# The second attention's maxima placed by columns plus a constant, and where the ring's two turnings stand

## The chip, the core and the metric

The kernel runs on one core of a Trainium2 chip. The time is that of the device, in microseconds (us), for one execution of the whole program; shorter is better. TensorE (PE in the profile) multiplies and writes PSUM, VectorE (DVE) reduces, ScalarE (ACT) takes exponentials and copies, GpSimd (POOL) prepares weights, and SyncE (SP) issues most DMAs.

## What is computed

The input is (4, 1024, 256), float32. Two blocks follow each other, each `x + layernorm(block(layernorm(x)))`:

```python
# block 1: 16 heads of 16, rope, no mask
attn = einsum('bhqd,bhkd->bhqk', q, k) * scaling
out = einsum('bhqk,bhkd->bhqd', softmax(attn), v)      # then @ out_w.T + out_b
# block 2: the same attention with a causal mask, then a gated FFN that it modulates
mod = 0.1 * tanh(attn @ A)
gate = silu(h @ W_in.T + mod * (h @ A) @ B)
out = residual + (gate * (h @ W_up.T)) @ W_down.T
```

The change touches only the two attentions: `attention(..., causal=False)` for layer 0 and `causal=True` for layer 1.

## The kernel before

The program is a sequence of stages on one core: projection and rope, attention of layer 0, output projection and the next inputs, attention of layer 1, feed forward. Each attention walks over 16 groups (4 batches by 4 groups of 4 heads, GH = 4). A group has two halves c of 512 queries (CH), and each half walks over key tiles kt of 128 keys: all eight in layer 0; in layer 1 four for c = 0 and eight for c = 1.

**Two streams of products.** For the group g, `keys_by_queries` (L880) multiplies the 128 keys of a tile by the queries of the half into one of three PSUM buffers `a_s`; these are the K products. ScalarE takes the exponential of each (L749) into `a_p`, and `weigh` (L905) multiplies these by the values and adds them into `a_o_ps`. The exponential needs the row maximum, which is folded into the K product as extra rows. So for the group g + 1 the kernel makes the scores a second time, queries by keys, in `score` (L856); these are the M products. They go into the ring, two PSUM buffers `a_ring` of 1024 columns used in turn, and VectorE reduces each filled buffer (L779) to `rmax`. One filling is a unit, `("max", qt, h, heads)`: the query tile qt, from head h on, so many heads. In layer 0 a unit is one head by 1024 keys. In layer 1 the widths grow with qt: 128, 256, 384 and 512 columns for c = 0 (1, 1, 2 and 2 units), and 640, 768, 896 and 1024 for c = 1 (4 units each, one head each).

Two further steps use the ring. The turning ("turn", L886, then L786 and L788 on VectorE) transposes the maxima of a half, VectorE negates them and SyncE places them by DMA (`place_max`) into the rows of the queries. The other ("out", L893, then L796 and L798) transposes the finished output of the half before, which ScalarE has copied (L754), and VectorE divides it; SyncE stores it. The nth use of the ring waits until use n - 2 has been read (`ring_free`).

**Masks.** In layer 1 a mask is added by two more matmuls (L827) of bf16: 512 and 256 columns ahead of a diagonal piece of K or the first query tile of M, 128 and 64 columns behind an M product that ends on the diagonal.

**Order.** Semaphores alone couple the engines, and each engine works in program order. The even groups lie in the lower 64 rows of the array's partitions and the odd ones in the upper, so that the K products of g and the M products of g + 1 use different halves. `ring_of(g, c)` decides which units, turning and output stand at which key tile: it adds up the columns of K per tile and the columns of M per unit, and gives a tile the units whose sum fits. In layer 1 `causal_tile` then merges the streams of one tile: it takes K while `had[0] <= had[1]`, where had counts what each stream's generator yielded, here the columns of each product. After the tile it issues the weighing of the tile before; for the tile where only half of the queries are left, the weighing is put off by one tile, so that two come together. In layer 0 `whole_group` alternates K and M one by one, and issues the weighing ahead of the last head's K product of each tile:

```python
for h in range(GH):
    if h == GH - 1:
        for step in before:
            weigh(*step)
    make_next(heads)
    if c or kt or h:
        make_maximum()      # makes a pending turning or output, then one M product
```

Of the kernel before, what the change touches and what calls it, by code (L numbers as in the profile page):

```python
# [30 lines left out]
P = 128  # L31
B, S, D = 4, 1024, 256
# [5 lines left out]
CH = 512  # L38
CT = CH // P
HALVES = S // CH  # L40
GH = 4
# [6 lines left out]
HALF = P // 2  # L48
# [15 lines left out]
LN_EPS, RMS_EPS = 1e-5, 1e-6  # L64
MOD_SCALE = 0.1
MASKED = -1e30


class Program:
# [69 lines left out]
def constants(p, block):  # L139
# [21 lines left out]
    def _(pool):  # L161
# [10 lines left out]
        for form, step in ((0, -1), (1, 1)):  # L172
            nc.gpsimd.affine_select(out=p.causal[:, form, :], in_=p.causal[:, form, :], compare_op=ALU.is_ge, fill=MASKED, base=0,
                                    pattern=[[step, P]], channel_multiplier=-step).then_inc(shaped, 1)
# [385 lines left out]
def attention(p, block, layer, causal, before, behind):  # L560
# [8 lines left out]
    with ExitStack() as ctx:  # L569
# [14 lines left out]
        ring_full, ring_free = sem("ring_full"), sem("ring_free")  # L584
# [25 lines left out]
        def first_q(kt, c):  # L610
            return max(kt * P - c * CH, 0) if causal else 0
# [3 lines left out]
        def pieces_of(g, kt, c):  # L615
            lo = first_q(kt, c)
            out = []
            if causal and c * CH + lo == kt * P:
                out.append((kt, 0, GH, lo, lo + P))
                lo += P  # L620
            if lo < CH:
                n = heads_a_bank(CH - lo)
                rest = [(kt, h, n, lo, CH) for h in range(0, GH, n)]
                out += [rest[h] for h in (0, 2, 1, 3)] if on_both(g, n) else rest
            return out
# [9 lines left out]

        def ring_of(g, c):

            done_before = (g, 0) if c else (g - 1, 1)  # L640
            turned = (g + 1, 0) if c else (g, 1)
            units = units_of(c) if g + 1 < GROUPS else []
            tiles = key_tiles(c)
            columns = [GH * (CH - first_q(kt, c)) for kt in tiles]
            area = [n * min((qt + 1) * P if causal else S, S) for qt, h, n in units]
            out, done, u = [], 0, 0
            for i, kt in enumerate(tiles):
                here = []
                done += columns[i]
                while u < len(units) and sum(area[:u + 1]) <= done:  # L650
                    here.append(("max", *units[u]))
                    u += 1
                if i == 0 and g >= 0 and turned[0] < GROUPS:
                    here.insert(1, ("turn", *turned))
                if i == 1 and done_before[0] >= 0:
                    here.append(("out", *done_before))
                out.append(here)
            assert u == len(units)
            return out
# [4 lines left out]
        ring_number, ring_end, turn_after = {}, {}, {}  # L664
# [155 lines left out]
        def _(pe):  # L820
# [12 lines left out]
            def score(g, number, qt, h, heads):  # L833
                q, k, base = pair_of(g)
                rows, ps = slice(base, base + SROWS), ring[number % 2]
                width = (qt + 1) * P if causal else S
                in_bank = heads_a_bank(width)
                filled = causal and width == P
                for i in range(heads):
                    for lo in range(0, width, CH):  # L840
                        hi = min(width, lo + CH)
                        added = causal and not filled and hi == width
                        bank, at = (lo // CH, 0) if width > CH else (i // in_bank, i % in_bank * width)
                        yield hi - lo
                        if qt == h == i == lo == 0:
                            if g == 2:
                                pe.wait_ge(ones_in, 16 * 2)
                            pe.wait_ge(qk_in[g % SLOTS], 16 * LOADS * (g // SLOTS + 1))
                        if i == lo == 0:
                            if number >= 2:  # L850
                                pe.wait_ge(ring_free, number - 1)
                            else:
                                before.ring(pe, number)
                        if filled and i % in_bank == 0:
                            mask(ps[:, bank, :].rearrange("p (n w) -> p n w", n=in_bank), base, 0, True)
                        last = nc.tensor.matmul(ps[:, bank, at:at + hi - lo], q[rows, qt // CT, h + i, qt % CT * P:(qt % CT + 1) * P], k[rows, h + i, lo:hi],  # L856
                                                start=not filled, stop=i % in_bank == in_bank - 1 if filled else not added)
                        if added:
                            last = mask(ps[:, bank, at + hi - lo - P:at + hi - lo].unsqueeze(1), base, 0, False)
                last.then_inc(ring_full, 1)  # L860

            def keys_by_queries(g, c, kt):
                for piece in pieces_of(g, kt, c):
                    _, h, heads, lo, hi = piece
                    n, width = piece_number[g, c, piece], hi - lo
                    diagonal = causal and c * CH + lo == kt * P
                    q, k, base = last_copy if on_both(g, heads) and h >= GH // 2 else pair_of(g)
                    rows = slice(base, base + AROWS)
                    for i in range(heads):
                        yield width  # L870
                        if kt == 0 and i == 0 and piece == pieces_of(g, kt, c)[0]:
                            pe.wait_ge(neg_in[c], 32 * (g + 1 if g < GROUPS - 1 else g + 2))
                            if g == GROUPS - 1 and c == 0:
                                pe.wait_ge(qk_in[GROUPS % SLOTS], 16 * LOADS * (GROUPS // SLOTS + 1))
                        if i == 0 and n >= SB:
                            pe.wait_ge(exp_done, n - SB + 1)
                        if diagonal and i == 0:
                            mask(s_ps[n % SB][:].rearrange("p (n w) -> p n w", n=heads), base, 1, True)
                        ps = s_ps[n % SB][:, i * width:(i + 1) * width]
                        last = nc.tensor.matmul(ps, k[rows, h + i, kt * P:(kt + 1) * P], q[rows, c, h + i, lo:hi],  # L880
                                                start=not diagonal, stop=not diagonal or i == heads - 1)
                    last.then_inc(s_full, 1)

            def turn_max(g, c, number):
                pe.wait_ge(ring_free, turn_after[g, c])
                nc.tensor.transpose(ring[number % 2][0:GH * CT, 0, 0:P], row_max[g % 2][:, c, :, :].rearrange("p h t -> p (h t)"),  # L886
                                    p.ident[:]).then_inc(ring_full, 1)

# [37 lines left out]
            def make_next(products):  # L926
                products[1] = next(products[0], None)
# [16 lines left out]
            def whole_group(g, before):  # L944


                def group_ring():
                    for c in range(HALVES):
                        for here in ring_of(g, c):
                            yield from ring_work(g + 1, (g, c), here)  # L950

                def make_maximum():
                    while maxima[1] == 0:
                        make_next(maxima)
                    if maxima[1] is not None:
                        make_next(maxima)

                maxima = begin(group_ring() if g + 1 < GROUPS else iter(()))
                for c in range(HALVES):
                    for kt, here in zip(key_tiles(c), ring_of(g, c)):  # L960
                        heads = begin(keys_by_queries(g, c, kt))
                        for h in range(GH):
                            if h == GH - 1:
                                for step in before:
                                    weigh(*step)
                            make_next(heads)
                            if c or kt or h:
                                make_maximum()
                        before = [(g, c, kt)]
                        if g + 1 == GROUPS:  # L970
                            for _ in ring_work(g + 1, (g, c), here):
                                pass
                while maxima[1] is not None:
                    make_next(maxima)
                return before
# [877 lines left out]
```

## Time and profile before

| | |
|---|---|
| median of 3 runs | 1987.44 us (1982.78 to 1992.25) |
| the profiled execution | 1994.35 us |
| its span, first to last instruction | 1992.4 us |
| mean granted TensorE clock | 0.955 of full speed |
| attention of layer 0 in steady work | 250 to 860 us |
| attention of layer 1 in steady work | 1140 to 1605 us |

A timeline row gives the start and the length in us, the engine, the line of the kernel, the operation with the tiles it writes and reads, the count of instructions merged, and in brackets how long the engine had been idle and who ended that. PEld is TensorE's loading of weights, which overlaps with the products. A row of the windows gives each engine's busy time in the window and how many instructions it had.

### The profile page before, as it was taken

What the parts mean: (1) busy time and instruction counts of PE and PEld (TensorE: products, weight loads), DVE (VectorE), ACT (ScalarE), POOL (GpSimd) and SP (SyncE); (2) the same over time, 40 slices, a digit from 0 to 9 for tenths busy, and PEclk for the clock granted to TensorE, in tenths of its full rate; (3) what the DMA queues carried; (4) which work ended last, traced back from release to release, by engine and by line L of the source; (5) the groups of instructions that cost most, each with busy time, mean ns of one, the idle gap of its engine ahead of it and who ended that gap; (6) DMA issues with size and microseconds to landing.
All of it is one profiled execution on the core that took longest, in us unless ns stands there. A gap on an engine that the chain in (4) does not pass through costs nothing.

```text
span 1992.4 us, 31450 instructions
## 1 busy us (share of the span) xinstructions
PE 1833.5 (92%) x11944; PEld 1043.4 (52%) x11960; DVE 1354.5 (68%) x1826; ACT 1096.6 (55%) x2066; POOL 301.3 (15%) x246
## 2 busy tenths in 40 slices
PE   6988999999999999996988999999999997999998
PEld 5773333333333333333654555555555545888886
DVE  6878888888888888834665677777777711333333
ACT  3321777777777777773331466666666643333332
POOL 4433000000000000001112253000000002334433
PEclk9995999999999999998997799999999967999999
DMA  6594344344334444002788774747364301112110
GB/s 235 201 286 78 46 60 62 50 60 61 49 49 59 60 60 62 18 10 68 262 257 243 113 111 67 93 76 97 55 92 58 57 7 46 43 49 77 42 43 22
DMA packets 176570, 173.43 MB, mean 87 GB/s; under 512 B 80076, under 2 KB 132828, under 8 KB 174396
## 3 DMA queue, kind: packets, MB, share of 16 engines
q1 hardware_dynamic: 172860, 164.09, 42.1%
q0 software_dynamic: 1648, 5.13, 1.0%
q10 hardware_dynamic: 1936, 2.50, 0.4%
q8 instruction: 83, 1.36, 0.3%
q14 instruction: 43, 0.35, 0.1%
HBM read 98.85 MB, written 71.30 MB: 85 GB/s over the span
## 4 chain that ended last, share of the span: by engine, by line
PE 52%; issue 24%; DVE 7%; ACT 6%; DMA 4%; POOL 4%; SPq 1%; POOLq 0%; DVEq 0%; ACTq 0%
PE a_o_ps L905 13%; PE a_s L880 11%; ACT a_p L749 6%; PE g_up_ps L1735 5%; PE a_ring L856 5%; PE g_down_ps L1774 5%; PE g_gate_ps L1735 4%; PE r_pair_ps L534 4%; DVE rmax L779 3%; PE f_row_ps L1346 2%; PE r_v_ps L521 1%; DMA g_whole<-in_w_gate 1%; DMA k_scr<-f_parts 1%; PE g_t_ps L1744 1%; PE f_unit_ps L1372 1%
## 5 line engine op out<-in xcount | busy, mean ns | idle before, releaser
L779 DVE TENSOR_REDUCE rmax<-a_ring 128x1 f32<-128x1024 f32 (+6 forms) x864 | 957.3, 1142 | 207.7 <-PE a_ring L827 127.9
L749 ACT ACTIVATE a_p<-a_s 128x512 f32<-128x512 f32 (+1 forms) x1632 | 847.8, 593 | 384.7 <-PE a_s L880 350.7
L905 PE MATMUL a_o_ps<-a_p,v 128*32 128x512 f32 (+3 forms) x3584 | 440.2, 571 | 0.8 <-ACT a_p L749 0.7
L856 PE MATMUL a_ring<-k,q 62*128 62x512 f32 (+3 forms) x896 | 353.4, 470 | 26.5 <-DVE rmax L779 24.6
L880 PE MATMUL a_s<-q,k 64*128 64x512 f32 (+3 forms) x1132 | 348.4, 400 | 17.0 <-ACT a_p L749 8.2
L856 PE MATMUL a_ring<-a_k,a_q 62*128 62x512 f32 (+3 forms) x896 | 328.5, 437 | 19.6 <-DVE rmax L779 17.6
L880 PE MATMUL a_s<-a_q,a_k 64*128 64x512 f32 (+3 forms) x1044 | 315.9, 396 | 17.1 <-ACT a_p L749 11.3
L880 PEld LDWEIGHTS a_s<-q,k 64*128 64x128 f32 x1132 | 177.4, 190 | 207.1 <-ACT a_p L749 178.9
L880 PEld LDWEIGHTS a_s<-a_q,a_k 64*128 64x128 f32 x1044 | 164.2, 192 | 180.2 <-ACT a_p L749 155.1
L856 PEld LDWEIGHTS a_ring<-k,q 62*128 62x128 f32 x896 | 157.9, 203 | 70.4 <-DVE rmax L779 55.1
L856 PEld LDWEIGHTS a_ring<-a_k,a_q 62*128 62x128 f32 x896 | 144.7, 184 | 44.6 <-DVE rmax L779 29.5
L905 PEld LDWEIGHTS a_o_ps<-a_p,v 128*32 128x32 f32 x3584 | 74.7, 109 | 108.5 <-issue 51.3
L1694 DVE TENSOR_TENSOR g_product<-v,g_up_ps 128x512 f32<-128x512 f32 x64 | 43.9, 686 | 127.5 <-PE g_up_ps L1735 127.5
L827 PE MATMUL a_ring<-mask,pick 64*128 64x64 bf16 (+3 forms) x928 | 127.6, 219 | 0.0
L1181 POOL MEMSET f_v<- 128x2048 f32 x2 | 3.6, 1806 | 739.0 <-DMA att_scr<-oout 739.0
L1605 POOL TENSOR_TENSOR k<-g_product,q 128x512 fp32r<-128x512 f32 x64 | 82.6, 1291 | 88.3 <-ACT q L1634 87.7
L1597 POOL TENSOR_TENSOR g_zT_lo<-g_zT,g_zT_hi 128x1024 fp32r<-128x1024 f32 x8 | 19.2, 2398 | 444.4 <-ACT g_zT_hi L1621 444.4
L1627 ACT ACTIVATE v<-g_gate_ps 128x512 f32<-128x512 f32 x64 | 38.5, 601 | 82.6 <-PE g_gate_ps L1761 71.4
L796 DVE RECIPROCAL rden<-a_ring 128x16 f32<-128x16 f32 x64 | 16.0, 251 | 86.0 <-PE a_ring L893 85.9
L827 PEld LDWEIGHTS a_ring<-mask,pick 64*128 64x128 bf16 x928 | 54.2, 99 | 38.0 <-issue 23.8
L1774 PE MATMUL g_down_ps<-g_lo_down,q 128*128 128x256 f32 x256 | 72.8, 285 | 0.0
L1774 PE MATMUL g_down_ps<-g_hi_down,k 128*128 128x256 f32 x256 | 72.6, 284 | 0.0
(177 smaller groups left out, 2308.8 us busy)
## 6 DMA issues: line engine op xcount, KB each, us to landing
v<-v_scr SPq DMA_DIRECT2D x64, 256.0 KB, 12.6
q<-q_scr SPq DMA_DIRECT2D x108, 128.0 KB, 7.2
k<-k_scr SPq DMA_DIRECT2D x54, 256.0 KB, 9.1
a_q<-q_scr SPq DMA_DIRECT2D x96, 128.0 KB, 7.3
a_k<-k_scr SPq DMA_DIRECT2D x48, 256.0 KB, 9.3
v_scr<-r_v SPq DMA_DIRECT2D x8, 1024.0 KB, 4.6
q_scr<-r_parts SPq DMA_DIRECT2D x16, 512.0 KB, 4.5
k_scr<-r_parts SPq DMA_DIRECT2D x16, 512.0 KB, 3.5
```

The source lines that it names most:

```text
L534: last = nc.tensor.matmul(pair_ps[u % 2][:, j, :], w_half[wh][:, name, kc, m * P:(m + 1) * P], xnT[h][xh][:, kc, :], start=kc == 0 and i = ...
L749: nc.scalar.activation(probs[j % 2][:, h:h + heads, lo:hi], s_ps[n % SB][:, 0:heads * (hi - lo)].rearrange("p (n w) -> p n w", n=heads), A ...
L779: nc.vector.tensor_reduce(out, scores, AX.X, ALU.max).then_inc(ring_free, 1)
L827: last = nc.tensor.matmul(ps[:, :, cols], p.pick[rows, half, :], p.masks[form][rows, half, cols].unsqueeze(1).broadcast_to([HALF, ps.shape ...
L856: last = nc.tensor.matmul(ps[:, bank, at:at + hi - lo], q[rows, qt // CT, h + i, qt % CT * P:(qt % CT + 1) * P], k[rows, h + i, lo:hi], st ...
L880: last = nc.tensor.matmul(ps, k[rows, h + i, kt * P:(kt + 1) * P], q[rows, c, h + i, lo:hi], start=not diagonal, stop=not diagonal or i == ...
L905: last = nc.tensor.matmul(o_ps[h * VW:(h + 1) * VW, lo:CH], va[g % VSETS][:, kt, h, :], probs[j % 2][:, h, lo:CH], start=kt == 0, stop=kt ...
L1346: last = nc.tensor.matmul(row_ps[:, t, :], srcT[:, kc, t * P:(t + 1) * P], weight[:, kc, :], start=kc == 0, stop=kc == KC - 1)
L1605: nc.gpsimd.tensor_tensor(hidden[1][:, f, :], product[f % 2], hidden[0][:, f, :].bitcast(F32), ALU.subtract).then_inc(hidden_done, 1)
L1694: nc.vector.tensor_tensor(product[f % 2], silu[f % 2], up_ps[f % 2][:], ALU.mult).then_inc(product_done, 1)
L1735: last = nc.tensor.matmul(ps, weight[:, kc, cols], sources[half][:, kc, :], start=start and j == 0, stop=stop and j == 2)
L1774: last = nc.tensor.matmul(down_ps[:, t, :], hidden[half][:, f, t * P:(t + 1) * P], weight[:, f, :], start=f == 0 and i == 0, stop=f == FC ...
```

## The change

`SWITCH = 64` is added, and a product of some width now costs `width + 64`. The costs of K pieces and M units include the masks. `ring_of` places the units by these costs, scaled so that both sums of a half are equal. In layer 1 the turning now stands behind all units of key tile 0 and not behind the first; its wait covers the ring's buffer as well. In layer 0 the output is put behind the first unit of key tile 1 and not behind the last, and a turning or an output that is pending is issued ahead of the weighing and not behind the next K product. The yields of both generators return the costs, so `causal_tile` alternates by them.

```diff
+        def cost(width):
+            return width + SWITCH
+
+        def piece_cost(piece):
+            _, _, heads, lo, hi = piece
+            return heads * cost(hi - lo) + (cost(CH) + cost(CH // 2) if causal and heads == GH and hi - lo == P else 0)
+
+        def unit_cost(unit):
+            qt, h, heads = unit
+            width = (qt + 1) * P if causal else S
+            masks = 0 if not causal else cost(CH) + cost(CH // 2) if width == P else heads * (cost(P) + cost(HALF))
+            return heads * sum(cost(min(width - lo, CH)) for lo in range(0, width, CH)) + masks
+
         def ring_of(g, c):
...
-            columns = [GH * (CH - first_q(kt, c)) for kt in tiles]
-            area = [n * min((qt + 1) * P if causal else S, S) for qt, h, n in units]
+            columns = [sum(piece_cost(piece) for piece in pieces_of(g, kt, c)) for kt in tiles]
+            area = [unit_cost(unit) for unit in units]
+            share = sum(columns) / max(sum(area), 1)
...
-                while u < len(units) and sum(area[:u + 1]) <= done:
+                while u < len(units) and sum(area[:u + 1]) * share <= done + 1:
...
-                    here.insert(1, ("turn", *turned))
+                    here.insert(len(here) if causal else 1, ("turn", *turned))
                 if i == 1 and done_before[0] >= 0:
-                    here.append(("out", *done_before))
+                    here.insert(len(here) if causal else 1, ("out", *done_before))
...
-                        yield hi - lo
+                        yield cost(hi - lo) + (cost(P) + cost(HALF) if added else cost(CH) + cost(CH // 2) if filled and i % in_bank == 0 else 0)
...
-                        yield width
+                        yield cost(width) + (cost(CH) + cost(CH // 2) if diagonal and i == 0 else 0)
...
-                pe.wait_ge(ring_free, turn_after[g, c])
+                pe.wait_ge(ring_free, max(turn_after[g, c], number - 1))
...
                             if h == GH - 1:
+                                while maxima[1] == 0:
+                                    make_next(maxima)
                                 for step in before:
                                     weigh(*step)
```

## Rows read from the trace of the kernel before

**Rows 1.** The page, busy us, share of the span and instructions.
```profile
PE 1833.5 (92%) x11944; PEld 1043.4 (52%) x11960; DVE 1354.5 (68%) x1826; ACT 1096.6 (55%) x2066; POOL 301.3 (15%) x246
```

**Rows 2.** Windows: time, busy us and instructions per engine, clock, DMA share, GB/s.
```profile
250.00:600.00 350.00, 332.31 (x2078) 130.12 (x2078) 313.67 (x313) 268.02 (x518) 0.00 (x0) 1.00 0.41 56
...
860.00:910.00 50.00, 42.40 (x240) 14.26 (x240) 6.55 (x12) 37.52 (x72) 0.00 (x0) 1.00 0.03 7
...
1300.00:1600.00 300.00, 280.39 (x2746) 163.18 (x2746) 220.04 (x274) 185.24 (x366) 0.00 (x0) 1.00 0.50 68
...
1600.00:1660.00 60.00, 51.94 (x255) 25.91 (x253) 4.96 (x10) 25.16 (x47) 0.94 (x1) 0.56 0.10 24
```

**Rows 3.** Waits between 1214 and 1610 us: total us, times, longest.
```profile
DVE rmax L779 <- PE a_ring L827: 91.5, 108, 1.2
```

**Rows 4.** Timeline of TensorE, one group of layer 1: the weighings.
```profile
1437.36 1.28 PE L905 MATMUL a_o_ps<-a_p,v 128*32 128x384 f32 x16
...
1441.61 0.43 PE L905 MATMUL a_o_ps<-a_p,v 128*32 128x128 f32 x8
...
1444.61 1.06 PE L905 MATMUL a_o_ps<-a_p,v 128*32 128x512 f32 x8
...
1447.67 1.28 PE L905 MATMUL a_o_ps<-a_p,v 128*32 128x384 f32 x16
...
1451.67 0.43 PE L905 MATMUL a_o_ps<-a_p,v 128*32 128x128 f32 x8
...
1455.31 1.06 PE L905 MATMUL a_o_ps<-a_p,v 128*32 128x512 f32 x8
...
1460.63 1.07 PE L905 MATMUL a_o_ps<-a_p,v 128*32 128x512 f32 x8
...
1464.75 1.07 PE L905 MATMUL a_o_ps<-a_p,v 128*32 128x512 f32 x8
...
1467.10 1.06 PE L905 MATMUL a_o_ps<-a_p,v 128*32 128x512 f32 x8
...
1470.15 1.07 PE L905 MATMUL a_o_ps<-a_p,v 128*32 128x384 f32 x12
```

**Rows 5.** Groups of instructions by form, 1214 to 1610 us, VectorE.
```profile
L779 DVE TENSOR_REDUCE rmax<-a_ring 128x1 f32<-128x768 f32 x48 | 43.7, 953 | 11.9 <-PE a_ring L827 11.9
```

**Rows 6.** Timeline of the same group: turning, output, last units.
```profile
1440.29 0.18 PEld L856 LDWEIGHTS a_ring<-a_k,a_q 62*128 62x128 f32 x1 [0.57 <-DVE rmax L779]
...
1444.05 0.63 PE L893 MATMUL a_ring<-ident,o 128*128 128x128 f32 x4 [0.16 <-DVE rmax L779]
...
1463.27 0.44 PE L880 MATMUL a_s<-a_q,a_k 64*128 64x384 f32 x1 [0.34 <-ACT a_p L749]
...
1463.27 0.44 PE L856 MATMUL a_ring<-a_k,a_q 62*128 62x384 f32 x1
...
1463.99 0.73 PE L856 MATMUL a_ring<-a_k,a_q 62*128 62x512 f32 x2
...
1468.10 0.49 PE L856 MATMUL a_ring<-a_k,a_q 62*128 62x512 f32 x1
...
1469.16 2.35 DVE L779 TENSOR_REDUCE rmax<-a_ring 128x1 f32<-128x1024 f32 x2 [1.06 <-PE a_ring L827]
```

**Rows 7.** Timeline of one query half of layer 0.
```profile
481.91 2.36 DVE L779 TENSOR_REDUCE rmax<-a_ring 128x1 f32<-128x1024 f32 x2 [0.26 <-PE a_ring L856]
...
482.71 1.06 PE L905 MATMUL a_o_ps<-a_p,v 128*32 128x512 f32 x8
...
484.13 0.28 PE L886 MATMUL a_ring<-ident,rmax 128*16 128x128 f32 x1
...
485.75 1.06 PE L905 MATMUL a_o_ps<-a_p,v 128*32 128x512 f32 x8
...
487.63 0.66 PE L893 MATMUL a_ring<-ident,o 128*128 128x128 f32 x4
...
489.46 1.06 PE L905 MATMUL a_o_ps<-a_p,v 128*32 128x512 f32 x8
```

More of the change, by code:

```diff
@@ L66 @@
 MASKED = -1e30
+SWITCH = 64
 class Program:
```

## The prediction, made before the changed kernel was run

> **What bounds the kernel now.** I read the page first. TensorE is busy 92% of the span, over bars that overlap [rows 1]. The table of windows says which stretches the change can touch: 250 to 600 us is the first attention (no mask), 1300 to 1600 us the second (causal). TensorE is busy 95% and 93% of them, at a clock of 1.00; VectorE is busy 90% and 73% [rows 2]. So neither engine has much room in layer 0, and in layer 1 VectorE has a quarter of the time free on average.
>
> The changed code decides only order: where the products for the maxima (M, head group g+1) stand among the products keys by queries (K, group g), and where the two reading steps of the ring stand: TURN (the maxima are transposed) and OUT (the finished output is transposed). K and M sit in different 64-row halves of the array, and their bars start together [rows 6], so M is nearly free beside K as long as nothing waits. What waits is shared: PE issues in order, the ring has two buffers, and an M product whose buffer VectorE hasn't read holds the K product behind it too. The other way round, VectorE waits 91.5 us between 1214 and 1610 us for masks that close a unit [rows 3].
>
> I then cut one group of layer 1 at the starts of its weighings (W, L905), one per key tile or pair of tiles [rows 4]. Write c0t1 for key tile 1 of query half 0. The steps are: c0t0 1437.36 to 1441.61, 4.25 us; c0t1 3.00; c0t2+3 3.06; c1t0 4.00; c1t1 3.64; c1t2 and t3 5.32 together; c1t4 4.12; c1t5 2.35; c1t6+7 3.05. Together 32.8 us a group.
>
> **The order, by walking the two versions of ring_of.** For c1 the maxima units per key tile are now 3,3,2,2,3,1,1,1; they become 2,2,2,1,3,2,2,2. For c0 they are 2,2,1,1 and become 1,2,2,1, where c0t1 now has the 4-head unit of 256 columns and one of 384. One reason for the late load: piece_cost charges masks to every piece with four heads of 128 columns. In c0t2 and c1t6 the second such piece has no mask, so these tiles are costed at 3328 where 2432 would be right. In layer 0 the scaled sums give the same units, two a tile; only TURN and OUT move.
>
> **Layer 1, per group.** A reduction takes 0.95 us for 768 scores [rows 5], and two of 1024 take 2.35 [rows 6], so 1.2 each.
> - c1t6+7. Before, two units of 1024 are made there, now four. After W, M has to be loaded, streamed and masked before VectorE can start: 1468.10 to 1469.16, 1.06 us [rows 6]. With W's 1.00 (1467.10 to 1468.10) the first reduction starts at 2.05 us and the second ends at 4.4 (two in 2.35). The fourth unit needs the buffer of the second; its two products and masks take 0.76 until W (1463.99 to 1464.75). Sum 5.2 us against 3.05: +2.15. VectorE's chain, not TensorE's streams, sets this step.
> - c0t0. Now the unit of 256 columns waits 0.57 us behind TURN for the ring, from there on at 1440.29, and takes four rounds of products and masks until 1441.61, a round at 0.3 [rows 4, 6]. It moves to t1, and only K products are left, paced by ScalarE: -0.55.
> - c0t1. That unit arrives here, and OUT must wait until its 1.22 us reduction ends: products from 0.35 after W, four rounds at 0.27 to 0.3, 0.25 to VectorE, the reduction, so OUT at about 1444.6 where it now starts at 1444.05 [rows 4, 6]: +0.55.
> - c0t2+3. A unit of 768 comes ahead of two of 1024. The last unit needs the buffer of that first one: W 1.0, products and masks 0.7, 0.25 to VectorE, reduction 0.95, then 0.76 to the next W: 3.7, +0.65.
> - c1t0 and c1t1. One unit fewer each. A plain step with two units is 2.66 us, 1.0 of it W. c1t0 becomes a double W of 1.2, plus 1.66, plus TURN at 0.3: 3.2, -0.8. c1t1 becomes a short W of 0.35, 1.66 and OUT's 0.6 plus some wait: 2.95, -0.7.
> - c1t2 and t3: the loop of ScalarE's last exponential, the K product behind it, W and the next K product sets 2.66 with two units or one: 0.
> - c1t4: the last unit stands at present alone behind the last K product for 0.76 us [rows 6]; the counted masks put K and M in step: -0.4. c1t5: 2.35 either way, as M then fits under K.
>
> Sum: 2.15 - 0.55 + 0.55 + 0.65 - 0.8 - 0.7 - 0.4 = +0.9 us a group. 15 groups have M products (the last has none): +14 us. The wait max(turn_after, number - 1) costs nothing by itself: for c0 both are equal, and in c1t0 it is the first unit's reduction, which is over by then. The negated maxima go out by SP's DMAs one unit later, but they are read only a query half later (10 us or more), so no queue behind them notices.
>
> Bounds: with c1t6+7 at 3.3 us, what W, two pairs of units at 0.76 each and the drains need if VectorE is never late, that term is +0.25 and the group -1.0: -15 us. With all of it felt and nothing back in c0t0 and c1t4: +1.85 x 15 = +28 us. I take +14, as the row of the two reductions is the nearer.
>
> **Layer 0, per query half** [rows 7]. TURN now stands ahead of W, and OUT follows the first unit of tile 1, also ahead of W. On the clock of the rows: W would be issued at 482.71, but TURN waits for the first of the two reductions from 481.91, so until 483.1, and takes its 0.28: W at 483.4, 0.7 late, and the K product, the exponential and the copy of the output with it (copied at about 486.05). OUT needs that copy and the reduction of the next unit (made at 484.4 to 485.0, reduced until 486.4): OUT at 486.45, W at 487.0, against 485.75 now, 1.25 late. But the stall that OUT now makes (487.63 until the W at 489.46) is gone: the next W comes at about 489.6 against 489.46. So the stall is moved, and +0.15 us is left per half; 30 halves, +5 us. Bounds -0.2 (OUT's stall removed whole) and +0.4 (TURN's wait comes on top) a half: -6 to +12.
>
> **Sum.** The profiled run is 1994.35 us, its span 1992.4. 1994.35 + 14 + 5 = 2013. It lies 6.9 above the median of 1987.44 (runs 1982.78 to 1992.25), so the prediction for the median is 2007 us, 1% slower. A step of 0.5%, 10 us, is about what this measurement can tell.
>
> **Rivals.**
> - The reordering does what its weights intend: VectorE's 27% of free time in layer 1 [rows 2] absorbs the late units, c1t6+7 takes 3.3 us by the M streams, c0t1 and c0t2+3 stay as they are. Then -0.55 - 0.8 - 0.7 - 0.4 + 0.25 = -2.2 us a group, -33 us: about 1955. It decides on one point, whether the fourth unit in c1t6+7 waits for the ring's buffer; it needs VectorE to be two units ahead at c1t6. Against it: four reductions are 4.7 us in a step of 3.05. Chance 0.13.
> - It cancels: gains and losses within 10 us (for instance c1t5 takes one unit early, or OUT's earlier place gains in layer 0): about 1990. For it: most edits swap one wait for another. Chance 0.15.
> - The clock falls. In the last group of layer 1, where M is missing, the granted clock is down to 0.56 between 1600 and 1660 us, though TensorE is busy 87%; layer 0's last group keeps 1.00 [rows 2]. A step of 5.2 us with 2 us of stall could do the same at c1t6+7, once in each group. The W and product streams of that stretch, some 3 us, would take twice as long: +3 x 15 = +45 on top, about 2052. Chance 0.05. The Trainium skill has this case in "TensorE: Matmul & The Clock Gate", section "A second HAM failure mode: psum-queue depth-cycling": idle moments between matmul groups that cycle through PSUM buffers make the gate oscillate. By that rule the time would be the 2052; the steady 1.00 over steps that stall 0.4 to 0.6 us now [rows 2, 6] speaks against it.
>
> **Numbers.** My forecast, 5 to 35 us slower by the ring's waits at c1t6+7, has 0.67. Faster by over 0.5%: 0.14 (the first rival and its edge). Within 0.5%: 0.17 (the second rival, and the low edge of the forecast). Slower: 0.69. The range 1984 to 2026 leaves out the first rival and the clock's fall, and what is beyond the bounds.
>
> **What would show it.** Starts of W in layer 1: c1t6+7 near 5.2 us, c0t1 and c0t2+3 near 3.6, c1t0 and c1t1 near 3.2 and 2.95, c0t0 3.7, c1t4 3.7, a group near 33.7. In layer 0 the steps of 3.04 and 3.71 become about 3.6 and 2.6, and the one ahead of them grows by 0.7. The waits of M's weight loads for VectorE should grow in layer 1. I am wrong if c1t6+7 stays near 3.3 us, if TURN or OUT wait longer than walked, or if the clock leaves 1.00 in the groups.

## The result and the profile after

| | before | changed |
|---|---|---|
| median | 1987.74 us (1982.78 to 1992.25, 4 runs) | 2016.0 us (2011.91 to 2018.02, 4 runs) |
| ratio, 95% interval | | 1.013 (1.010 to 1.016) |
| profiled execution | 1994.35 us, span 1992.4 | 2017.17 us, span 2015.3 |

The changed kernel is slower by 1.3%, 28 us by the medians; I had forecast 20. The two profiled executions differ by 22.8 us. Of that, 6.6 us come between the first and the last weighing of layer 0 (711.7 us before, 718.3 after) and 17.0 us between those of layer 1 (538.1 and 555.1); what lies around them gives back 0.8.

Windows of the changed kernel, as [rows 2]: a steady stretch of layer 0; layer 0's last group; nearly two groups of layer 1 at full clock; 3.4 us in which the clock had fallen; the end of layer 1.

```profile
250.00:600.00 350.00, 322.59 (x2058) 128.78 (x2050) 307.42 (x310) 262.76 (x511) 0.00 (x0) 1.00 0.40 55
865.00:915.00 50.00, 42.39 (x239) 14.30 (x240) 6.67 (x12) 37.52 (x72) 0.00 (x0) 1.00 0.03 7
1285.00:1345.00 60.00, 54.85 (x536) 31.25 (x539) 41.83 (x55) 36.69 (x75) 0.00 (x0) 1.00 0.68 98
...
1281.40:1284.80 3.40, 3.40 (x29) 1.75 (x21) 1.20 (x3) 0.62 (x2) 0.00 (x0) 0.51 0.00 0
1622.00:1682.00 60.00, 53.29 (x241) 25.90 (x241) 4.87 (x11) 23.81 (x45) 0.00 (x0) 0.53 0.08 17
```

TensorE's share fell in both layers, from 95% to 92% in layer 0 and from 93% to 91% in layer 1, and no other engine's rose: over a whole group most of the added time is time in which TensorE waits. The fourth row is new: the clock of the second attention was 1.00 from group to group in [rows 2].

Timeline of TensorE in the changed kernel, one group of layer 1, to be read against [rows 4]; the weighings are L921 now, OUT is L909:

```profile
1217.67 0.42 PE L921 MATMUL a_o_ps<-a_p,v 128*32 128x128 f32 x8
1220.84 0.63 PE L909 MATMUL a_ring<-ident,o 128*128 128x128 f32 x4 [0.69 <-DVE rmax L795]
1221.39 1.06 PE L921 MATMUL a_o_ps<-a_p,v 128*32 128x512 f32 x8
1225.29 1.28 PE L921 MATMUL a_o_ps<-a_p,v 128*32 128x384 f32 x16
...
1228.42 0.42 PE L921 MATMUL a_o_ps<-a_p,v 128*32 128x128 f32 x8
...
1231.21 1.06 PE L921 MATMUL a_o_ps<-a_p,v 128*32 128x512 f32 x8
...
1236.53 1.06 PE L921 MATMUL a_o_ps<-a_p,v 128*32 128x512 f32 x8
1240.19 1.07 PE L921 MATMUL a_o_ps<-a_p,v 128*32 128x512 f32 x8
1242.54 1.06 PE L921 MATMUL a_o_ps<-a_p,v 128*32 128x512 f32 x8
1247.59 1.28 PE L921 MATMUL a_o_ps<-a_p,v 128*32 128x384 f32 x16
...
1251.19 0.42 PE L921 MATMUL a_o_ps<-a_p,v 128*32 128x128 f32 x8
```

The steps from one weighing to the next, in us (the forecast is the step before plus the predicted difference):

| step | before | forecast | changed |
|---|---|---|---|
| c0t1 | 3.00 | 3.55 | 3.72 |
| c0t2+3 | 3.06 | 3.7 | 3.90 |
| c1t0 | 4.00 | 3.2 | 3.13 |
| c1t1 | 3.64 | 2.95 | 2.79 |
| c1t2, t3 | 5.32 | 5.32 | 5.32 |
| c1t4 | 4.12 | 3.7 | 3.66 |
| c1t5 | 2.35 | 2.35 | 2.35 |
| c1t6+7 | 3.05 | 5.2 | 5.05 |
| c0t0 | 4.25 | 3.7 | 3.60 |
| group | 32.79 | 33.7 | 33.52 |

Timeline of the changed kernel inside c1t6+7: VectorE's reductions without a gap, and the products of the third and fourth unit behind them, each 0.3 to 0.4 us idle:

```profile
1244.41 3.49 DVE L795 TENSOR_REDUCE rmax<-a_ring 128x1 f32<-128x1024 f32 x3 [0.32 <-PE a_ring L843]
...
1245.69 0.49 PE L872 MATMUL a_ring<-k,q 62*128 62x512 f32 x1 [0.42 <-DVE rmax L795]
...
1246.83 0.73 PE L872 MATMUL a_ring<-k,q 62*128 62x512 f32 x2 [0.30 <-DVE rmax L795]
```

The end of one reduction frees a buffer at 1245.6, the next at 1246.8, and the last products start there; W follows 0.76 us behind their start, at 1247.59. The windows of this step, first in the changed kernel, one group on and without its first 0.04 us, then in the kernel before:

```profile
1276.10:1281.10 5.00, 4.28 (x41) 2.58 (x40) 4.69 (x5) 2.56 (x5) 0.00 (x0) 1.00 0.00 0
1467.10:1470.15 3.05, 3.05 (x33) 1.98 (x32) 1.99 (x2) 2.28 (x5) 0.00 (x0) 1.00 0.00 0
```

Of the 2.0 us that the step gained, TensorE is idle for 0.72 and busy for 1.28 more: the products of two more units, which run there with few K products left beside them.

Waits of TensorE's weight loads in layer 1 (total us, times, longest), in 396 us of the kernel before (1214 to 1610) and of the changed one (1231 to 1627), for M behind VectorE and for K behind ScalarE:

```profile
PEld a_ring L856 <- DVE rmax L779: 24.6, 53, 1.0
PEld a_s L880 <- ACT a_p L749: 19.5, 27, 0.9
...
PEld a_ring L872 <- DVE rmax L795: 15.5, 35, 0.6
PEld a_s L896 <- ACT a_p L765: 56.5, 125, 0.9
```

The prediction had M's waits grow as one of its signs. They shrank in sum: TensorE's idle time behind VectorE in c0t0 (0.38 us), c1t0 (0.76) and most of that in c1t1 is gone, and what came in its place in c0t1, c0t2+3 and c1t6+7 (0.5, 0.2 and 0.7 more) is less. What grew is the waiting of K's weight loads for ScalarE; part of it costs nothing, as c1t2 and t3 have some of it and stayed at 5.32 us.

Layer 0 of the changed kernel, against [rows 7]:

```profile
484.43 0.28 PE L902 MATMUL a_ring<-ident,rmax 128*16 128x128 f32 x1 [0.40 <-DVE rmax L795]
484.63 1.06 PE L921 MATMUL a_o_ps<-a_p,v 128*32 128x512 f32 x8
487.81 0.63 PE L909 MATMUL a_ring<-ident,o 128*128 128x128 f32 x4 [0.49 <-DVE rmax L795]
488.37 1.06 PE L921 MATMUL a_o_ps<-a_p,v 128*32 128x512 f32 x8
490.98 1.06 PE L921 MATMUL a_o_ps<-a_p,v 128*32 128x512 f32 x8
```

TURN waits 0.40 us for VectorE ahead of a W, OUT 0.49 us ahead of the next; the W after that follows OUT's by 2.61 us, where it took 3.71 before. A half takes 22.66 us instead of 22.43.

### The profile page after: what moved, and what is told of

It reads as the page before. It is cut to its first block, busy times and chain, and to the rows that moved or that the text cites. A ratio compares the mean times of both kernels' runs of the same rounds, so it can differ in the third digit from the quotient of the medians.

```text
span 2015.3 us, 31450 instructions
## 1 busy us (share of the span) xinstructions
PE 1831.5 (91%) x11944; PEld 1040.9 (52%) x11960; DVE 1349.0 (67%) x1826; ACT 1088.3 (54%) x2066; POOL 301.1 (15%) x246
## 4 chain that ended last, share of the span: by engine, by line
PE 50%; issue 25%; DVE 9%; ACT 7%; POOL 4%; DMA 4%; SPq 1%; POOLq 0%; DVEq 0%; ACTq 0%
PE a_o_ps L921 13%; PE a_s L896 11%; ACT a_p L765 6%; PE g_up_ps L1753 5%; DVE rmax L795 5%; PE g_down_ps L1792 4%; PE g_gate_ps L1753 4%; PE r_pair_ps L535 3%; PE f_row_ps L1364 2%; PE a_ring L872 1%; PE r_v_ps L522 1%; DMA g_whole<-in_w_gate 1%; PE a_ring L909 1%; DMA k_scr<-f_parts 1%; PE g_t_ps L1762 1%
## 5 line engine op out<-in xcount | busy, mean ns | idle before, releaser
L921 PE MATMUL a_o_ps<-a_p,v 128*32 128x512 f32 (+3 forms) x3584 | 445.1, 577 | 0.8 <-ACT a_p L765 0.7
L872 PE MATMUL a_ring<-k,q 62*128 62x512 f32 (+3 forms) x896 | 348.2, 467 | 16.1 <-DVE rmax L795 15.8
L896 PEld LDWEIGHTS a_s<-q,k 64*128 64x128 f32 x1132 | 181.6, 192 | 237.6 <-ACT a_p L765 219.8
L921 PEld LDWEIGHTS a_o_ps<-a_p,v 128*32 128x32 f32 x3584 | 75.7, 110 | 97.8 <-ACT a_p L765 58.9
L1792 PE MATMUL g_down_ps<-g_hi_down,q 128*128 128x256 f32 x256 | 72.1, 282 | 0.3 <-POOL k L1623 0.3
```

The costliest lines, as they stand in the source:

```text
L921: last = nc.tensor.matmul(o_ps[h * VW:(h + 1) * VW, lo:CH], va[g % VSETS][:, kt, h, :], probs[j % 2][:, h, lo:CH], start=kt == 0, stop=kt ...
L1792: last = nc.tensor.matmul(down_ps[:, t, :], hidden[half][:, f, t * P:(t + 1) * P], weight[:, f, :], start=f == 0 and i == 0, stop=f == FC ...
```

## Experiments

The ratios are to the kernel before, run on the same chip; "c1 as a,b,..." are the units per key tile of the second query half.

**Layer 0 alone.** Layer 1 as before: `ring_of` by columns, turning and yields put back for the causal case.

> Layer 1 is put back to the order of before (placement by columns, yields, turning); only layer 0's two edits stay. Theory (the stall of OUT is moved to TURN and not removed): the steps around the turning are 3.3, 3.7 and 2.6 us, a half costs +0.2 to 0.25 us, 30 halves +6.6 us, so ratio to before 1.003. Rival (layer 0's edits are neutral and all of the change's loss is in layer 1): 1.000. The clock stays at 1.00 in layer 1 between 1140 and 1605 us in both.

Ratio 1.0051 (1.0021 to 1.0081). The steps are 3.27, 3.72 and 2.61 us, a half 22.65: +0.22 us, 30 halves +6.6 us. Layer 1's group is 32.78. But the clock did fall in layer 1, twice, +2.1 us each, though the order there equals that of the kernel before, whose trace has no fall in those groups.

**Layer 0, taken apart.** In the first kernel the line `while maxima[1] == 0: make_next(maxima)` ahead of the weighing is left out, in the second the output's place is `here.append(("out", *done_before))` again; layer 1 as before in both.

> Layer 1 as before; in layer 0 the output stands after the first unit of key tile 1 as in the change, but nothing is issued ahead of the weighing. Theory (the loss in layer 0 is the turning ahead of the weighing): the step of the turning stays at 3.04 us, OUT's step is 3.6 instead of 3.73, -0.1 us a half, -3 us, ratio 0.999. Rival (the early output itself is what costs, as it meets the copy of the output and a reduction that is not done): the two steps together longer than 6.77 us, ratio 1.002 or more.

> Layer 1 as before; in layer 0 the turning or output is issued ahead of the weighing where it is pending there, but the output stands behind the last unit of key tile 1 as before. Theory (the turning ahead of the weighing waits for a reduction and holds the weighing): the step ahead of the turning's grows to 3.3 us, the turning's own shrinks from 3.04 to 2.7, OUT's stays 3.73: a half 22.7 to 22.85 us against 22.43. Rival (only the output's move costs): 22.43.

The early output alone: steps 3.05 and 3.55, a half 22.24, 0.19 less than before; ratio 0.9988 (0.9959 to 1.0016). Ahead alone, in its single run: 3.27, 2.71, 3.74, a half 22.78, +0.35. So in layer 0 the change holds one gain of 0.19 us a half, which shows in the steps and not in the time of the runs, and one loss of 0.35 to 0.42, and the loss is the turning that keeps W waiting.

**Layer 1: order and place apart.** First the yields return costs and everything else is as before; then placement and turning are the changed ones and both `yield cost(...)` are bare widths again.

> Only the yields of the two streams are weighted (columns plus 64, masks counted); placement, turning and layer 0 as before. Theory (the loss is in the placement): c1t4 gains 0.2 to 0.4 us because the last unit no longer stands alone, all other steps stay: -2 to -6 us, ratio 0.998. Rival (the weights as such do harm, as K is held back behind M's waits): slower by 5 us or more, 1.003 or above, with longer steps where a tile has three units.

> Only the placement by costs and the turning at the end of key tile 0 in layer 1; yields count bare columns as before, layer 0 as before. Theory (VectorE's chain sets c1t6+7): that step is 5.0 to 5.3 us here too, a group 33.5 to 34.1 us against 32.8, +12 to +20 us plus what the clock takes, ratio 1.007 to 1.013. Rival (placement and weights have to go together, the late units are only slow under a wrong order): well below or above that, c1t6+7 at another length than 5.05.

Order alone: c1t4 3.76 instead of 4.11, a group 32.43, -0.35 us, 15 groups -5 us; ratio 0.9993 (0.9967 to 1.0020), so by the steps it gains, by the time it can't be told from no change. Placement alone: c1t6+7 5.24, but c1t0 and c1t1 are 3.55 and 3.13 where the changed kernel has 3.13 and 2.79, a group 34.9. Ratio 1.0248 (1.0201 to 1.0295), some 49 us, about twice the upper end that I expected. The steps give 15 x 2.1 = 32 of it, and five short falls of the clock inside the groups of its trace (below) about 8; the rest is not accounted for. The weighted order wins back 1.4 us a group of what the placement loses.

**The second query half as before.** `while u < len(units) and (u < sum(counts[c][:i + 1]) if causal else ...)` with counts 1,2,2,1 and 3,3,2,2,3,1,1,1.

> The changed kernel, but the second query half of layer 1 has its units per key tile as before (3,3,2,2,3,1,1,1). Theory: c1t6+7 returns from 5.05 to 3.05 us, c1t0 and c1t1 return to 3.9 and 3.65, a group takes 32.9 to 33.1 us against 33.5, and the clock no longer falls in single groups because the long stall was what let it fall: together -6 to -9 us by the ring and -8 us by the clock against the changed kernel, about 2000 us, ratio 1.006. Rival for the clock (it falls by any arrangement with a slower step somewhere, c0t2+3 included): falls stay, about 2008 us.

c1t6+7 is 3.00 (TensorE's rows of this kernel, weighings of c1t5 and of the next step):

```profile
1311.37 1.06 PE L921 MATMUL a_o_ps<-a_p,v 128*32 128x512 f32 x8
1314.38 1.28 PE L921 MATMUL a_o_ps<-a_p,v 128*32 128x384 f32 x16
```

A group is 33.30 us, only 0.22 less than changed: what c1t6+7 gets back, c1t0, c1t1 and c1t4 take again (3.85, 3.72, 3.76). So most of the changed kernel's +0.73 a group stays with c1 placed as before; it is in c0t1 and c0t2+3. Against order alone (32.43), this kernel differs in layer 1 only in the placement of c0 and the turning, and its group is 0.87 longer. The clock fell in no group. Ratio 1.0066 (1.0036 to 1.0097): that is what the steps give, 15 x 0.51 + 6.6 = 14 us. The changed kernel is another 11 to 13 us slower, of which the steps explain 3; the clock falls in its groups and not here.

**Masks counted only where there are masks**, and **one more unit late**: `kt * P % CH == lo and kt // CT == c` in place of `heads == GH and hi - lo == P`, which gives c1 as 2,2,2,2,2,3,1,2; and c1 as 2,2,2,1,2,2,2,3.

> The changed kernel with masks counted only for diagonal pieces, so the second query half of layer 1 gets 2,2,2,2,2,3,1,2 units (changed: 2,2,2,1,3,2,2,2). Theory (VectorE's chain from the ring): three units fall in c1t6+7, which takes 3.8 to 4.0 us instead of 5.05, but c1t5 with three units goes from 2.35 to 3.6; the group stays at 33.5 us within 0.3, ratio 1.010 to 1.013. Rival (the miscount is the flaw of the change): the group returns to 32.8 us or less and the ratio to 1.003.

> The changed kernel with one more unit moved from c1t4 to c1t7: 2,2,2,1,2,2,2,3. Theory (in c1t6+7 each further unit costs a whole reduction of 1024 scores, as the products wait for the buffer): the step goes from 5.05 to 6.1 us, c1t4 stays at 3.5, a group 34.4 us, +13 us against the changed kernel, ratio 1.020. For the clock, theory (a longer wait of TensorE lets it fall more often): more falls than the five of the changed kernel, mean clock below 0.950. Rival (falls come by chance with any order): two to five falls, mean clock as in the changed kernel, 0.953.

Masks right: c1t5 3.73, c1t6+7 3.92, a group 33.72, ratio 1.0111 (1.0064 to 1.0157), again what the steps give (21 us), with no fall of the clock in a group. The miscount isn't the flaw; it only picks which step is overfull. One more late, VectorE and TensorE of that kernel, with the weighings around c1t6+7 and the products of its last two units:

```profile
1206.49 5.62 DVE L795 TENSOR_REDUCE rmax<-a_ring 128x1 f32<-128x896 f32 x5 [0.27 <-PE a_ring L843]
```
```profile
1204.67 1.07 PE L921 MATMUL a_o_ps<-a_p,v 128*32 128x512 f32 x8
...
1208.77 0.73 PE L872 MATMUL a_ring<-a_k,a_q 62*128 62x512 f32 x2 [0.30 <-DVE rmax L795]
...
1209.90 0.73 PE L872 MATMUL a_ring<-a_k,a_q 62*128 62x512 f32 x2 [0.30 <-DVE rmax L795]
...
1210.66 1.28 PE L921 MATMUL a_o_ps<-a_p,v 128*32 128x384 f32 x16
```

The step is 5.99 us, 0.94 more for one unit more. The last units follow each other by 1.13 us, as the reductions do, and TensorE is busy for 0.83 of it and idle for 0.30; in the whole step it is idle 0.8 us. A group is 34.35. Ratio 1.0158 (1.0095 to 1.0222); two of the four runs lay at 2009 to 2012 us with a mean clock of 0.964 to 0.966, two at 2036 with 0.945.

**The turning alone.**

> Only the turning of layer 1 moves to the end of key tile 0, everything else as before. Theory (it is neutral, as the wait's maximum costs nothing): c0t0 4.25 to 4.4 us, c1t0 and c1t1 together as before within 0.1 (7.63), a group 32.8 us within 0.1. Rival (the turning behind the last unit meets a reduction that is not done, and the next unit waits for the negation): a group 33.0 us or more.

A single run: c0t0 3.85, where I expected 4.25 or more, but the c0t1 after it 3.42, c1t0 and c1t1 3.84 and 3.72, a group 32.73 instead of 32.78. Neutral in sum, as costed; that it shifts 0.4 us from one step to the next I had not seen.

**A placement by hand.** Layer 0, turning and c0 as before, weighted yields, c1 as 3,2,2,2,3,2,1,1; then the same with layer 0's early output.

> Layer 0, turning and the first query half as before; weighted yields; units of the second half of layer 1 placed by hand as 3,2,2,2,3,2,1,1 per key tile (before 3,3,2,2,3,1,1,1; changed 2,2,2,1,3,2,2,2). Theory (a unit more costs nothing in a step whose reductions fit, and one less in c1t1 frees it of the ring's wait ahead of OUT): c1t1 falls from 3.64 to 2.8 us, c1t4 to 3.75, c1t5 stays at 2.35 with two units, c1t6+7 stays at 3.05: a group 31.6 against 32.8 us, 15 groups -17 us, ratio 0.991. Rival (what is taken out of c1t1 comes back in c1t3 or c1t5, as VectorE's work is the same in sum): a group 32.4 as with the weighted yields alone, -5 us, ratio 0.998.

> The hand placement of layer 1 (group 31.5 us) with layer 0's output after the first unit of key tile 1, nothing ahead of the weighing (half 22.24 us). Theory (the two gains are in different layers and add): -17 to -19 us and -6 us by the steps at full clock, about 1961 us, ratio 0.985 to 0.987. Rival (they do not add, or what the clock takes hides the smaller one): ratio 0.988 as without the layer 0 edit.

```profile
1436.43 0.43 PE L921 MATMUL a_o_ps<-a_p,v 128*32 128x128 f32 x8
1439.14 1.07 PE L921 MATMUL a_o_ps<-a_p,v 128*32 128x512 f32 x8
...
1448.22 1.07 PE L921 MATMUL a_o_ps<-a_p,v 128*32 128x512 f32 x8
1450.63 1.06 PE L921 MATMUL a_o_ps<-a_p,v 128*32 128x512 f32 x8
```

The rows are TensorE's in the first of the two: c1t1 is 2.71 us, c1t5 with two units 2.41 (1448.22 to 1450.63). A group is 31.52, 1.26 us less than before; 0.9878 (0.9833 to 0.9923), median 1964.5 us. With the early output 0.9873 (0.9829 to 0.9917), median 1968.96: layer 0's half is 22.26, but the runs spread over 22 us and don't show the gain. These two beat both kernels.

**The changed kernel again.**

> The changed kernel once more, for its clock. Theory (the waits of TensorE in c1t6+7 let the clock fall in single groups, besides the end of layer 1): mean clock of its runs below that of the kernel before by 0.003 to 0.006, falls inside the groups in the profile again, each costing 1.5 us; ratio 1.011 to 1.014. Rival (the falls of the first profile were chance, the kernel before has as many): no difference in mean clock, ratio 1.009 as the steps at full clock give.

Ratio 1.0123 (1.0083 to 1.0163), median 2012.67. The mean clock of its six runs is 0.9545, 0.003 below that of its own runs of the kernel before, the low edge of what I expected. Its second trace has five short falls of the clock (3.4 us each) inside the groups; the first has four, and a fifth as the last group begins. The traces with the changed placement of c1 or a later one (these two, placement alone, one more late), where c1t6+7 takes 5.05 to 5.99 us, have 18 short falls between 1150 us and the start of the last group. Each began between 0.3 us before and 0.5 us behind the W that ends c1t6+7. One more late also has two long ones, of 17 and 31 us, which began 1.3 and 1.7 us ahead of that W, and a short one in the first group, 0.9 us ahead of it. One of the short ones in the second trace of the changed kernel (mean clock of the middle window 0.51):

```profile
1385.00:1415.40 30.40, 27.62 (x272) 15.92 (x276) 21.69 (x27) 18.27 (x37) 0.00 (x0) 1.00 0.61 80
1415.40:1418.80 3.40, 3.40 (x29) 1.63 (x21) 1.25 (x2) 0.60 (x1) 0.00 (x0) 0.51 0.02 5
1418.80:1450.00 31.20, 28.43 (x272) 16.29 (x270) 22.29 (x29) 19.37 (x39) 0.00 (x0) 1.00 0.59 78
```

With c0 as before and c1t6+7 at 3.0 us there are none to two in a trace, six in eight traces, and those began 1.3 to 1.5 us behind the short W that ends c1t0, the 4.0 us step in which TensorE is idle 0.76 us for VectorE. With c0 changed and c1t6+7 at 3.0 or 3.9 us (c1 as before, masks right) there is none. A changed group with a fall takes 35.1 instead of 33.5 us. Over all runs, the mean clock was 0.954 in ten runs of the changed kernel and 0.958 in 57 of the one before; single runs of one kernel scatter by about 0.005.

## Why the prediction was right in direction and in most steps, and what it had wrong

- **c1t6+7, the step that was to decide.** Forecast 5.2, measured 5.05, and the ring's waits stand where the walk put them. The run with one unit more (+0.94) and the one with c1 as before (3.00) show that the number of units there sets it. But the waits are smaller than I took them: not 2 us of stall but 0.72, and 1.3 us of products. Without those waits the step would be about 4.3 us (an estimate, 5.05 less 0.72), so my lower bound of 3.3 us, "if VectorE is never late", was 1 us too low. The sign that M's waits for VectorE grow in layer 1 failed as well (24.6 us before, 15.5 after).
- **The other steps of c1** (c1t0 -0.87, c1t1 -0.85, c1t4 -0.46) gained 0.3 us more in sum than forecast. Over the whole of c1 the change is close to neutral, -0.2 us.
- **c0t0, c0t1, c0t2+3.** Forecast -0.55, +0.55, +0.65; measured -0.65, +0.72, +0.84. Here lies most of what remains of the loss, which my text put at c1t6+7: +2.0 there is paid back by its neighbours, +0.9 in c0 isn't. In the time of the runs about half of the loss still goes with the placement of c1 (1.0123 to 1.013 against 1.0066), but mostly by the clock and not by the waits that I had priced.
- **The sum of layer 1.** 0.9 us forecast, 0.73 measured, 15 groups +11 us instead of +14.
- **Layer 0.** Forecast +0.15 a half, measured +0.22: +6.6 instead of +5. TURN and OUT wait where I walked them to; the step of TURN was 3.72 where I had about 3.6. The two edits have opposite signs.
- **The clock is the step that failed.** The sum held it at 1.00 in the groups, and I gave its fall 0.05, in every group with +45 us. It fell in about one group in three (four and five of 15), +1.6 us each: 6.5 and 8 us in the two traces. The steps alone are 11 + 6.6 = 18 us, 0.9%; with the falls 24 to 26, which is the 1.2 to 1.3% measured. The rule of the Trainium skill that stood beside this rival ("TensorE: Matmul & The Clock Gate", "A second HAM failure mode: psum-queue depth-cycling") agrees with these traces in kind, as the clock goes down and up again between products that cycle through the ring, though only in part of the groups. That the waits in c1t6+7 make it fall isn't settled: the place of the falls and their absence with c1 as before speak for it, but masks right has two steps of 3.7 to 3.9 us, one with 0.55 us of waiting, and no fall, and layer 0 alone fell twice with layer 1 unchanged. No run changed the waits of that step alone.
- **The first rival** (VectorE's free quarter absorbs the late units, 1955 us) fell: VectorE's average says nothing of a step with four reductions, and by the estimate above TensorE's own products would have kept that step above 4 us in any case. More than half of its 2.2 us a group was nonetheless there to be had: with the units spread by hand a group takes 1.26 us less.

## What to carry to other kernels

Where two streams share one engine's order and a ring of two buffers, place the second stream by what its consumer takes in each step (here reductions against the step's length), not by the columns that the producer streams: four reductions of 1.2 us in a step of 3 us cost 2 us, one less in a step that ended on the ring gained 0.9. Count the products beside it as well: a late unit has little of the other stream to run under. An edit with several parts should be taken apart before it is dropped: of this one, the weighted order and the early output gain by the steps (0.35 us a group and 0.19 us a half, too little for the time of the runs to tell), the new placement and the turning ahead of the weighing lose.

## What was not expected of the hardware

The same kernel spreads over 26 us (1974.42 to 2000.55 in 29 runs), and time goes with the mean granted clock: 1974.42 at 0.968, 2000.55 at 0.951. Much of that may be the last group of layer 1, which has no M products. The kernel before spent it at 0.56 in its trace [rows 2]; with the turning alone, whose last group is the same but for the turning's place, the trace shows

```profile
1605.00:1665.00 60.00, 45.29 (x261) 25.57 (x262) 7.31 (x16) 26.50 (x49) 3.63 (x2) 0.86 0.15 43
```

and that run took 1980.6 us. From the start of its first weighing to that of its last, the last group took 47.1 us in the one trace and 32.6 in the other; the two runs differ by 13.8 us. So a change of half a per cent in this kernel needs many runs, or the starts of the weighings, which repeat within 0.02 us.
